# Turning the centred rows and scaling the values: the preparation of two attention layers reordered

**Profile.** How to read it: one execution, slowest core, us unless ns; L and a number is a source line. 1 busy time by engine, 2 the same in 40 slices (tenths; PEclk the granted TensorE clock), 3 DMA queues, 4 the chain that set the end, 5 groups by cost and what they waited for, 6 DMA issues and landing times. The chain is left out here.

```text
span 520.8 us, 6620 instructions; the slowest of 8 cores (514.0 to 520.8 us)
## 1 busy us (share of the span) xinstructions
PE 439.4 (84%) x2236; PEld 309.1 (59%) x2236; DVE 396.0 (76%) x667; ACT 346.3 (66%) x551; POOL 207.4 (40%) x180
## 2 busy tenths in 40 slices
PE   1865959999982779999999999999995876898795
PEld 0765323333330557777787778787763655487495
DVE  3258478999945499989898989898984593597595
ACT  3464467888844488777777777777773581683781
POOL 2898058999961244333333333333320240000000
PEclk9996888999997599999999999999999699899998
DMA  4950000000000000000000000000000000000000
GB/s 85 286 97 0 1 2 0 1 1 0 0 3 0 0 0 1 1 1 2 0 1 1 2 0 1 2 1 1 0 1 0 1 2 0 1 0 2 0 1 21
DMA packets 10480, 6.74 MB, mean 13 GB/s; under 512 B 8272, under 2 KB 9424, under 8 KB 10448
## 3 DMA queue, kind: packets, MB, share of 16 engines
q1 hardware_dynamic: 10448, 6.33, 5.1%
HBM read 6.07 MB, written 0.26 MB: 12 GB/s over the span
## 5 line engine op out<-in xcount | busy, mean ns | idle before, releaser
L635 POOL TENSOR_SCALAR l_prob<-l_prob,l_rowinv 128x1024 f32<-128x1024 f32 x72 | 81.0, 1125 | 168.4 <-DVE l_rowinv L630 168.4
L655 ACT ACTIVATE l_pt_hi<-l_ps_turn 128x512 fp32r<-128x512 f32 x144 | 78.7, 597 | 39.7 <-PE l_ps_turn L644 38.6
L617 DVE CUSTOM_DVE_ANT_0 l_prob<-l_ps_score,mask 128x1024 f32<-128x1024 f32 x72 | 87.7, 1219 | 18.3 <-PE l_ps_score L810 13.8
L663 DVE TENSOR_TENSOR l_pt_lo<-l_ps_turn,l_pt_hi 128x512 fp32r<-128x512 f32 x144 | 92.3, 683 | 2.3 <-ACT l_pt_hi L655 1.8
L624 ACT ACTIVATE l_prob<-l_prob,l_negmax 128x1024 f32<-128x1024 f32 x72 | 83.1, 1155 | 12.9 <-DVE l_negmax L617 12.9
L149 POOL TENSOR_TENSOR l_r<-l_r,l_ex 128x1024 f32<-128x1024 f32 x32 | 75.7, 2390 | 23.2 <-ACT l_ex L548 22.9
L644 PEld LDWEIGHTS l_ps_turn<-ident,l_prob 128*128 128x128 f32 x576 | 66.8, 141 | 27.4 <-POOL l_prob L635 10.8
L644 PE MATMUL l_ps_turn<-ident,l_prob 128*128 128x128 f32 x576 | 76.6, 275 | 7.7 <-DVE l_pt_lo L663 5.6
L810 PE MATMUL l_ps_score<-l_xhh,y 128*128 128x512 f32 x128 | 52.1, 407 | 1.4 <-DVE y L941 1.4
L810 PE MATMUL l_ps_score<-l_xll,y 128*128 128x512 f32 x128 | 51.4, 401 | 0.0
L542 ACT ACTIVATE l_r<-l_zc,l_nagg 128x1024 f32<-128x1024 f32 x32 | 36.7, 1148 | 15.7 <-DVE l_zc L421 15.7
(11 more groups left out here) (278 smaller groups left out, 756.5 us busy)
## 6 DMA issues: line engine op xcount, KB each, us to landing
pairs<-in_adj_dram SPq DMA_DIRECT2D x4, 1024.0 KB, 11.7
l_ww<-in_L_gnn_Wh_dram SPq DMA_DIRECT2D x2, 256.0 KB, 15.6
l_wo<-in_L_gnn_W_out_dram SPq DMA_DIRECT2D x2, 256.0 KB, 10.9
x<-in_x_dram SPq DMA_DIRECT2D x1, 256.0 KB, 2.9
l_r<-in_L_gnn_H_dram SPq DMA_DIRECT2D x1, 256.0 KB, 4.5
out_dram<-x SPq DMA_DIRECT2D x1, 256.0 KB, 2.6
l_w_in<-in_L_gnn_W_dram SPq DMA_DIRECT2D x4, 16.0 KB, 2.4
l_fcw<-in_L_gnn_fcW_dram SPq DMA_DIRECT2D x2, 32.0 KB, 10.0
```

The costliest lines, as they stand in the source:

```text
L617: self.nc.vector.tensor_tensor_reduce(out=self.prob[i % 4][:], in0=self.ps_score[i % 2][:], in1=mask, scale=-1.0, scalar=3.0e38, op0=ALU.a ...
L635: self.nc.gpsimd.tensor_scalar(self.prob[i % 4][:], self.prob[i % 4][:], self.rowinv[:, i % 4:i % 4 + 1], 1.0, ALU.mult, ALU.mult).then_in ...
L655: self.nc.scalar.activation(self.part(self.pt_hi, i, j), self.ps_turn[j][:].rearrange("p (k n) -> p k n", n=P), ACT.Copy).then_inc(self.hi ...
L663: self.nc.vector.tensor_tensor(self.part(self.pt_lo, i, j), self.ps_turn[j][:].rearrange("p (k n) -> p k n", n=P), self.part(self.pt_hi, i ...
```

**Old kernel.**

| what | before |
|---|---|
| time, median of 3 runs (range) | 523.16 us (521.59 to 528.97) |
| the profiled execution's own time | 522.88 us |
| its span, slowest core | 520.8 us (514.0 to 520.8 us over the cores) |
| PE busy | 439.4 us, 84% |
| VectorE busy | 396.0 us, 76% |
| ScalarE busy | 346.3 us, 66% |
| GpSimd busy | 207.4 us, 40% |
| granted clock of TensorE, mean | 0.942 on the slowest core |

**Reference program.**

```python
h = jnp.maximum(_layernorm(x, axis=-1), 0.0)          # (x - m) / sqrt(v + eps), then the floor
# layer 2
hw = h @ weight
e = leaky_relu((hw @ a[:D])[:, None] + (hw @ a[D:])[None, :], 0.2)
x = x + softmax(adj * e, axis=-1) @ hw + bias          # adj with ones on its diagonal
# layer 3
h = jnp.maximum(_layernorm(x, axis=-1), 0.0)
wh = h @ W.T
e = leaky_relu((wh @ a[:F])[:, None] + (wh @ a[F:])[None, :], 0.2)
x = x + elu(softmax(where(adj > 0, e, NEG), axis=-1) @ wh)
```

**Modification.** TensorE turns the rows when they are centred, ahead of the norm's factor. The floor moves to the copies out of PSUM; the factor (positive, one for a row) is multiplied onto `values` as they are copied out. The column scores are made from the last column of the scaled values, spread over the partitions by products with the identity, and `w_d` goes. One unread product of two is dropped ahead of the turning; four are added: behind the first `lean`, behind the first mask, and behind the turning of tiles 0 and 1. ScalarE makes `w_all` ahead of the squares, and floors the first half of the rows between the squares and the root.

```diff
-    def on_vector(self, dve, x, hx):
+    def on_vector(self, dve, x, hx, unscaled=None):
 ...
             vector.tensor_reduce(self.var[:, part], self.squares[:, part], AX.X, ALU.add).then_inc(self.varied, 1)
+        if unscaled is not None:
+            unscaled()
         dve.wait_ge(self.rooted, 1)
         vector.reciprocal(self.rstd[:], self.root[:]).then_inc(self.inverted, 1)
+        if unscaled is not None:
+            return
         dve.wait_ge(self.inverted, 1)
 ...
-    def on_scalar(self, act, hx):
+    def on_scalar(self, act, hx, ahead=None, between=None):
         self.nc.scalar.activation(self.early[:], self.eps[:], ACT.Sqrt)
+        if ahead is not None:
+            ahead()
         for k, part in enumerate(self.parts):
 ...  the squares
+        if between is not None:
+            between()
         act.wait_ge(self.varied, 2)
 ...  the root
-            keep_busy(ps_d[:, halves[0]], 2)
+            keep_busy(ps_d[:, halves[0]], 1)
             for q in range(2):
-                pe.wait_ge(norm.normed, q + 1)
+                pe.wait_ge(norm.centred, q + 1)
                 for k in range(TPH * q, TPH * (q + 1)):
                     last = nc.tensor.transpose(ps_xt[0:F, k * P:(k + 1) * P], hx[:, k, :], ident[:])
                 last.then_inc(xt_turned, 1)
 ...
+            def spread_scores(q):
+                pe.wait_ge(v_copied, q + 1)
+                for m in range(TPH * q, TPH * (q + 1)):
+                    last = nc.tensor.matmul(ps_d[:, m * P:(m + 1) * P], values[:, m, F + 1:F + 2].broadcast_to([P, P]),
+                                            ident[:], start=True, stop=True)
+                last.then_inc(d_made, 1)
+
-            pe.wait_ge(w_ready, 2)
-            pe.wait_ge(xt_copied[0], 1)
-            value_rows(0)
+            pe.wait_ge(w_ready, 1)
             for q in range(2):
                 pe.wait_ge(xt_copied[q], 1)
-                nc.tensor.matmul(ps_d[:, halves[q]], w_d[:], x_t[:, halves[q]], start=True, stop=True)\
-                    .then_inc(d_made, 1)
-            value_rows(1)
+                value_rows(q)
+            for q in range(2):
+                spread_scores(q)
             keep_busy(ps_out[1][:], 2)
 ...
+            pe.wait_ge(leaned, 1)
+            keep_busy(ps_out[1][:], 1)
+            pe.wait_ge(masked, 1)
+            keep_busy(ps_out[1][:], 1)
             for i in range(NT):
                 turn_tile(i)
+                if i < 2:
+                    keep_busy(ps_out[1][:], 1)
                 if i >= 1:
                     sum_tile(i - 1)
             sum_tile(NT - 1)
 ...  VectorE
-            norm.on_vector(dve, x, hx)
-            dve.wait_ge(xt_turned, 2)
-            nc.vector.tensor_copy(x_t[:, halves[1]], ps_xt[0:F, halves[1]]).then_inc(xt_copied[1], 1)
-            def copy_values(q):
+            def floor_rows():
+                dve.wait_ge(xt_turned, 2)
+                nc.vector.tensor_scalar(x_t[:, halves[1]], ps_xt[0:F, halves[1]], 0.0, None, ALU.max)\
+                    .then_inc(xt_copied[1], 1)
+            def scale_values(q):
+                tiles = slice(TPH * q, TPH * (q + 1))
                 dve.wait_ge(v_made, q + 1)
-                nc.vector.tensor_copy(values[:, TPH * q:TPH * (q + 1), :],
-                                      ps_v[:, q * HALF:q * HALF + TPH * COLS].rearrange("p (k c) -> p k c", c=COLS))\
+                dve.wait_ge(norm.inverted, 1)
+                nc.vector.tensor_tensor(values[:, tiles, :],
+                                        ps_v[:, q * HALF:q * HALF + TPH * COLS].rearrange("p (k c) -> p k c", c=COLS),
+                                        norm.rstd[:, tiles].unsqueeze(2).broadcast_to([P, TPH, COLS]), ALU.mult)\
                     .then_inc(v_copied, 1)
+            norm.on_vector(dve, x, hx, floor_rows)
+            for q in range(2):
+                scale_values(q)
 ...
-            copy_values(0)
             for i in range(NT):
                 edges(i)
-                if i == 0:
-                    copy_values(1)
-                else:
+                if i >= 1:
                     invert(i - 1)
                     untie(i - 1)
 ...  ScalarE: w_all moves into `ahead`, w_d goes, the copy of x_t becomes a Relu in `between`
-            norm.on_scalar(act, hx)
+            norm.on_scalar(act, hx, mixed_weights, floor_rows)
             fn(early[:], eps[:], ACT.Exp)
-            fn(w_d[:], ps_out[1][0:F, 1:2].broadcast_to([F, P]), ACT.Copy).then_inc(w_ready, 1)
-            fn(x_t[:, halves[0]], ps_xt[0:F, halves[0]], ACT.Copy).then_inc(xt_copied[0], 1)
```

More of the change, by code:

```diff
@@ L1204, in edge_layer @@
     w_all = sb("w_all", [F, COLS])
-    w_d = sb("w_d", [F, P])
     values = sb("values", [P, NT, COLS])
@@ L1280, in sum_tile @@
                 pe.wait_ge(v_copied, 2)
-                if i < 2:
-                    pe.wait_ge(w_ready, 2)
-                else:
+                if i >= 2:
                     pe.wait_ge(made, i - 1)
@@ L1374, in _, with mixed_weights, floor_rows @@
             fn(w_other[:], ps_out[0][0:F, 0:F], ACT.Copy).then_inc(w_copied, 1)
-            norm.on_scalar(act, hx)
-            fn(early[:], eps[:], ACT.Exp)
[L1377 to L1380, removed]
-            fn(w_d[:], ps_out[1][0:F, 1:2].broadcast_to([F, P]), ACT.Copy).then_inc(w_ready, 1)
-            act.wait_ge(xt_turned, 1)
-            fn(x_t[:, halves[0]], ps_xt[0:F, halves[0]], ACT.Copy).then_inc(xt_copied[0], 1)
+            def mixed_weights():
+                act.wait_ge(w_mixed, 1)
+                act.wait_ge(w_copied, 1)
+                fn(w_all[:, 0:F], weights.w[:] if weighted else w_other[:], ACT.Copy)
+                fn(w_all[:, F:COLS], ps_out[1][0:F, 0:2], ACT.Copy).then_inc(w_ready, 1)
+            def floor_rows():
+                act.wait_ge(xt_turned, 1)
+                fn(x_t[:, halves[0]], ps_xt[0:F, halves[0]], ACT.Relu).then_inc(xt_copied[0], 1)
+            norm.on_scalar(act, hx, mixed_weights, floor_rows)
+            fn(early[:], eps[:], ACT.Exp)
             def lean(i):
```

**Forecast.** The preparations were taken as a serial chain over three engines, the heads of the tile loops as bound by TensorE. A gain of 1.9 us a layer, less 0.9, nets 1.0, 2 us in all: 523.16 becomes 521.0, range 518.6 to 523.6.

**After the run.** Slower: a run takes 1.1% more time than it did.

The changed kernel took 529.01 us (median of 19 runs, 526.17 to 532.08), against 523.43 us for the kernel before in the same rounds. The ratio is 1.011, interval 1.0089 to 1.013: slower by 5.6 us. The profiled execution took 529.19 us, with a span of 527.1 us on its slowest core, core 3, and 514.0 us on the shortest, core 5. PE was busy 453.8 us (86%), VectorE 394.4, ScalarE 345.9, GpSimd 207.8.

What follows compares the result with a forecast made beforehand.

Steps and rivals of the forecast that it cites:

- The loop's head gives back 0.9 us a layer: Head of both tile loops: the unread product behind tile 1 stands between turning and summing, without a wait, costing about 0.9 us.
- The turning starts about 1.6 us earlier: Preparation: turning waits only for centred rows and one unread product, ending between 483.9 and 484.6, not 485.17; gains 0.6 to 1.25.
- From the turning's end to the first lean: Preparation: floor, half the value products, scaling one half and four spreading products take 2.6 to 2.8, gaining 0.8 to 0.95.
- The strongest way to slower: Preparations and loops: half speed through turning, values and spreading eats the gain; unread products cost two 0.9 places per loop; about 525.
- The products behind the first lean, the first mask and tile 0: Three of the added unread products, up to tile 0 of each loop: they fall into TensorE's waits, so only tile 1's costs.

**Why the kernel became slower and the prediction was wrong.**

**The main cause** is the unread product (a product that nothing reads, there to keep TensorE busy) that was dropped ahead of the turning of the rows. With one instead of two, TensorE's granted clock stayed at 0.50 (1.2 GHz) through the preparation of a layer (from its row sums to the first `lean`) in nine of sixteen cases (eight cores, two layers), although the engine was busy without a gap. The value products (rows by weights) took 3.7 us instead of 2.0 and the products that spread the column scores 3.8 instead of 2.05, and the preparation took 12.0 us; in the kernel before it took 8.8 to 9.5. This is shown from both sides. Taken alone from the kernel before, one of the two products raised 524.3 to 530.7 us, with all sixteen preparations at 11.5 to 11.6 us; put back alone in the changed kernel, it brought 529.0 down to 526.2 us, half of the loss of 5.6 us.

The other half lies in the loop over the tiles: about 0.8 us a layer for the unread product behind tile 1, and about 0.6 us in layer 2 for a negation on GpSimd, which follows by subtraction (with both mended the rest of layer 2 went from 29.1 to 27.7 us, that of layer 3, which has no negation, from 29.0 to 28.2). With the dropped product put back, the one behind tile 1 taken out and VectorE waiting for the negation, the kernel took 524.4 us, level with the kernel before.

The Trainium skill, "TensorE: Matmul & The Clock Gate", section "What's actually happening", names two states of this clock, 1.2 and 2.4 GHz; the windows agree, with 0.50 and 1.00 and mixtures only where the level changes inside a window.

Point by point, the prediction of 521 us:

- *The loop's head gives back 0.9 us a layer.* Right for the product behind tile 1: it stands in the chain with 0.86 us, and the rest of layer 3 went from 28.2 to 29.0.
- *The turning starts about 1.6 us earlier and takes up to 2.1 us at half clock.* Nearly right on core 3: it started 2.8 us behind the layer's first row sum instead of 4.2, and took 1.9 us. But it finished early into a stretch that stayed slow.
- *From the turning's end to the first lean, 2.6 to 2.8 us instead of 3.56.* This is the step that failed, twice. It priced the products at full clock right after saying that the engine ran at half; at half clock the stretch took 7.4 us on core 3 (from the turning's end at 486.9 to 494.26). And it was too short even at full clock, where core 4 took 4.3 us (481.70 to 485.97): the eight value products (1.97) and the eight spreading products (2.05) run one after the other, and spreading costs as much as the score products that it replaced (1.93). I had counted half of each as hidden, while the first lean waits for the last of them. The seven preparations that were not struck took 8.3 to 8.8 us, a gain on the same core and layer of the kernel before of 0.3 to 1.0, on average 0.6, and not 1.9.
- *The strongest way to slower: the clock stays at half through turning, values and spreading; 525 us.* This is the mechanism that came about, priced too low: it was taken to eat the gain and no more, and the unread products in the loops to add the 2 us. In fact half clock adds 1.7 us to the value products and 1.7 us to the spreading in each layer that it strikes, and made the preparation 2.5 to 3.2 us longer than before. Three cores, struck in both layers, took 82.1 us for the two, where no core had taken more than 75.3. It should have been the likeliest case: in the trace of before two unread products took 3.51 us there and 1.98 later on, so the clock rose only at their end, and one was being taken away. Those rows were also from one of the better cores: in ten of the sixteen preparations of the kernel before, the turning itself still ran at half clock, 1.8 to 1.9 us instead of 1.05.
- *The products behind the first lean, the first mask and tile 0 fall into waits and cost nothing.* Right, but they did hold something. With two products ahead of the turning, VectorE waiting for the negation and none of the four added, the clock fell at the loop's head and the kernel took 532.8 us; with these three added, 524.4 us. The new order had left TensorE about 1 us more idle time there (2.31 us instead of 1.27 in layer 2), since the second half of the value products now runs ahead of the first lean. That this gap is why the clock fell is likely, but not shown by itself: with one product ahead and none added, the clock stayed at 1.00 behind 2.03 us of idle time in layer 3.
- *Not foreseen:* moving a 0.43 us copy from between VectorE's first two masks lets the second mask start before GpSimd's negation, which then took 1.10 us instead of 0.19 and held up the exponent of tile 0 by 0.9 us. The Trainium skill, "SBUF — State Buffer", section "Who interferes with whom", says that a VectorE instruction with two inputs in SBUF contends with a GpSimd instruction that reads SBUF, for ports that one of them holds alone, and that the order of issue decides which of them waits. The trace agrees: the mask has two such inputs, started first (454.03) and ended at 455.25, and the negation ended at 455.30. With VectorE waiting for the negation it took 0.19 us again.

What stays open: why the clock rose in the turning or the value products on some cores and layers of the changed kernel and not on others, with the same instructions; why it once fell while the spreading ran without a gap; and why it fell behind 2 us of idle time at the loop's head in one run and not in another.

**What to carry to other kernels.**

An instruction that nothing reads can be the most valuable one of its stage: before dropping it, read the granted clock of the windows behind it, not only whether it stands on the path. When work is moved forward in TensorE's order, look at both ends: what now runs before the clock has risen, and how long a gap the move leaves behind it, here 2.3 us at the head of the loop instead of 1.3. Price a group of small float32 products by a like group in the trace, all of them one after the other, at the clock that the windows just ahead of them show. Columns alone mislead: at full clock eight products of 66 columns took 1.97 us, and eight of 128 columns 2.05.

**What the runs showed of the hardware.**

The granted clock stayed at 0.50 for 11 us in which PE was busy in every window (1.90 of 1.90, 1.80 of 1.80, 3.60 of 3.60, 3.80 of 3.80 us), with one wide unread product, then turning, 66-column and 128-column products. With two wide products at the head of the same sequence it reached 1.00 before or during the value products in all 48 preparations of the three profiled executions that had them. After 2.3 us without a product it fell from 1.00 to 0.50 and stayed there for more than 11 us of nearly unbroken turning and summing. Behind 2.03 us without one it fell on all eight cores in one run, and stayed at 1.00 on four cores in another. A 128x1 negation on GpSimd took 1.10 us instead of 0.19 when a mask on VectorE had started 0.17 us ahead of it.
